# Attention layers: the last tile's transposes moved between two halves of an earlier tile's weighing

## The diff under test

On TensorE the last tile's transposes leave the place between the weighing of tiles end-3 and end-2 and go between the key halves of tile end-3's weighing. VectorE makes the low part of tile end-2 ahead of the finish of tile end-3, as it did already for the last tile. GpSimd makes its low part of the last tile before the norm constants of tile end-3 and not after them. ScalarE's exponential waits for the low parts of two tiles before, and only the rounded high part still waits for that tile's weighing. The same work is done with the same instructions.

```diff
@@ gpsimd
                 for g in range(l * T, (l + 1) * T):
-                    if g + 1 < (l + 1) * T:
+                    if g + 2 < (l + 1) * T:
                         p_low(g + 1)
                     if g > l * T:
                         affine(g - 1)
+                    if g + 3 == (l + 1) * T:
+                        p_low(g + 2)
                     norm_consts(g)
@@ scalar, exps(g)
                     if g >= 2 and h == 0:
-                        act.wait_ge(out_full, g - 1)
+                        act.wait_ge(prob_low_1, g - 1)
+                        act.wait_ge(prob_low_2, 2 * (g - 1))
                     act.activation(prob[g % 2][:, half, :], ps_t[:, h * HALF:(h + 1) * HALF].rearrange("p (t n) -> p t n", n=P),
                                    ACT.Exp).then_inc(exp_done, 1)
                 for h in range(2):
                     half = slice(h * T // 2, (h + 1) * T // 2)
                     act.wait_ge(exp_done, 2 * g + h + 1)
+                    if g >= 2 and h == 0:
+                        act.wait_ge(out_full, g - 1)
                     act.activation(prob_hi[g % 2][:, half, :], prob[g % 2][:, half, :], ACT.Copy).then_inc(prob_high, 1)
@@ tensor
-            def weigh(g):
+            def weigh(g, keys=range(T)):
...
-                for k in range(T):
+                for k in keys:
...
-                mm.then_inc(out_full, 1)
+                if keys[-1] == T - 1:
+                    mm.then_inc(out_full, 1)
...
                 for g in range(first, end):
                     if g + 2 < end:
                         scores(g + 2)
-                    if g + 1 < end:
+                    if g + 2 < end:
                         turn(g + 1)
                     if g >= end - EARLY and l + 1 < L:
                         fill(l + 1, g - end + EARLY)
-                    weigh(g)
+                    if g == end - 3:
+
+                        weigh(g, range(T // 2))
+                        turn(end - 1)
+                        weigh(g, range(T // 2, T))
+                    else:
+                        weigh(g)
@@ vector
-                    if g == end - 2:
+                    if end - 3 <= g < end - 1:
                         p_low(g + 1)
                     finish(g)
-                    if g < end - 2:
+                    if g < end - 3:
                         p_low(g + 1)
                     statistics(g)
```

## The program it belongs to

```python
# L2 (weights folded in the kernel)             # L3, twice
Q, K, V = x @ Wq, x @ Wk, x @ Wv                q, kk = x @ Wq.T + bq, x @ Wk.T + bk
sc = where(adj == 0, -inf, Q K^T * scale)       scores = where(mask, -1e10, q kk^T / SCALE)
w = softmax(sc)                                 attn = where(mask, 0, softmax(scores))
y = x + (w @ V) @ Wo + bo                       ctx = (attn @ x) @ Wc.T
x = layer_norm(y, gamma, beta)                  x = layer_norm(x + ctx, ln_g, ln_b)
```

## The kernel as it stood

| | us |
|---|---|
| median of 3 runs | 484.18 (482.42 to 484.68) |
| the profiled execution's own time | 484.54 |
| its span, slowest core | 482.7 (cores 476.7 to 482.7) |
| TensorE matmul busy | 444.1 (92%) |
| VectorE busy | 358.8 (74%) |
| ScalarE busy | 274.3 (57%) |
| GpSimd busy | 163.5 (34%) |

### One profiled run, no edit

The page is one execution under the profiler, slowest core; times in us unless marked ns, Lnnn a source line. Parts: engine busy times, 40 slices in busy tenths (PEclk is TensorE's granted clock), DMA queues, the critical chain, the costliest instruction groups (busy, mean ns, idle before and its releaser), DMA issues. The chain is left out here.

```text
span 482.7 us, 9791 instructions; the slowest of 8 cores (476.7 to 482.7 us)
## 1 busy us (share of the span) xinstructions
PE 444.1 (92%) x3784; PEld 390.9 (81%) x3784; DVE 358.8 (74%) x742; ACT 274.3 (57%) x472; POOL 163.5 (34%) x271
## 2 busy tenths in 40 slices
PE   7797899999999999999889997999989999899994
PEld 6695677888788778798868996899988899788983
DVE  5675989899899977866656886568846887668773
ACT  2235989898888887536054653444344454436460
POOL 2110350111011101120001773246881288703886
PEclk9797999999999999999999998999999999999999
DMA  7299801101109110420063212200000000000001
GB/s 167 83 194 211 196 1 45 47 10 37 45 22 285 58 28 23 164 85 0 9 206 126 88 43 53 80 1 1 0 1 1 1 1 1 0 1 3 22 23 44
DMA packets 17966, 29.08 MB, mean 60 GB/s; under 512 B 3448, under 2 KB 13056, under 8 KB 17920
## 3 DMA queue, kind: packets, MB, share of 16 engines
q1 hardware_dynamic: 17904, 28.46, 21.6%
q10 hardware_dynamic: 16, 0.00, 0.0%
HBM read 21.11 MB, written 1.05 MB: 46 GB/s over the span
## 5 line engine op out<-in xcount | busy, mean ns | idle before, releaser
L1567 DVE CUSTOM_DVE_ANT_0 heads_score<-heads_ps_s,bias_bias 128x1024 f32<-128x1024 f32 x64 | 77.8, 1217 | 10.5 <-PE heads_ps_s L1458 10.5
L1396 ACT ACTIVATE heads_prob<-heads_score,heads_row_min 128x1024 f32<-128x1024 f32 x64 | 73.5, 1149 | 16.1 <-DVE heads_row_min L1567 14.4
L1484 PEld LDWEIGHTS heads_ps_t<-ident,heads_prob 128*128 128x128 f32 x512 | 58.8, 142 | 23.1 <-ACT heads_prob L1396 10.7
L1484 PE MATMUL heads_ps_t<-ident,heads_prob 128*128 128x128 f32 x512 | 69.2, 278 | 7.1 <-DVE heads_attT_lo L1587 2.5
L371 PE MATMUL att_ps_o<-v_hi,att_prob_hi 128*128 128x258 f32 x192 | 56.3, 293 | 3.9 <-DVE att_y L549 2.2
L341 ACT ACTIVATE att_prob<-att_ps_t 128x512 f32<-128x512 f32 x48 | 26.1, 596 | 55.8 <-PE att_ps_t L443 55.8
L957 POOL TENSOR_TENSOR bias_bias<-bias_bias,bias_edges 128x1024 f32<-128x1024 f32 x8 | 19.1, 2389 | 111.9 <-DVE bias_bias L943 111.9
L272 POOL TENSOR_TENSOR att_prob_lo<-att_prob,att_prob_hi 128x256 fp32r<-128x256 f32 x48 | 34.8, 745 | 57.4 <-ACT att_prob_hi L346 57.4
L372 PE MATMUL att_ps_o<-v_lo,att_prob_hi 128*128 128x258 f32 x192 | 54.2, 282 | 0.0
L373 PE MATMUL att_ps_o<-v_hi,att_prob_lo 128*128 128x258 f32 x192 | 54.0, 282 | 0.0
L1458 PE MATMUL heads_ps_s<-k_stack,q_stack 96*128 96x512 f32 x128 | 46.8, 449 | 2.9 <-PEq L980 2.5
(11 more groups left out here) (333 smaller groups left out, 1140.2 us busy)
## 6 DMA issues: line engine op xcount, KB each, us to landing
bias_bias<-adj SPq DMA_DIRECT2D x8, 512.0 KB, 4.1
mask<-adj SPq DMA_DIRECT2D x4, 1024.0 KB, 5.9
dir_adj_sb<-adj_turned SPq DMA_DIRECT2D x8, 512.0 KB, 3.5
k_stack<-mask SPq DMA_DIRECT2D x6, 512.0 KB, 8.8
q_stack<-mask SPq DMA_DIRECT2D x6, 384.0 KB, 10.7
mask<-L_gnn_w SPq DMA_DIRECT2D x2, 1024.0 KB, 10.7
x_a<-x SPq DMA_DIRECT2D x4, 256.0 KB, 5.3
out<-x_a SPq DMA_DIRECT2D x8, 128.0 KB, 1.7
```

Source lines behind the costliest of these rows:

```text
L1396: act.activation(prob[n % 2][:], score[n % 3][:], ACT.Exp, bias=row_min[n % 3][:], scale=-1.0, accum_out=sums[g % 3][:, h:h + 1]).then_inc ...
L1484: mm = pe.transpose(bank("turn", n, k)[:, c * P:(c + 1) * P], prob[n % 2][:, at:at + P], ident[:])
L1567: dve.tensor_tensor_reduce(score[n % 3][:], ps_s[n % 2][:], bias.bias[g % 2][:], 1.0, 3.0e38, ALU.add, ALU.min, row_min[n % 3][:]).then_in ...
```

## Forecast, written ahead of the run

TensorE was taken to bound the attention layers, the change acting only at layer ends; 0.75 (third) + 0.75 (second) + 0.3 (first) gave +1.8 us, 484.2 to 486.0 us, with 8 chances in 10 for 484.2 to 487.4 us.

## Measured

New time over old: 1.0091, so slower.

| | before | after |
|---|---|---|
| median, us | 484.43 (4 runs) | 489.45 (4 runs) |
| ratio | | 1.0091, 95% interval 1.0055 to 1.0127 |
| profiled execution's span, slowest core | 482.7 | 484.6 |
| attention stage, per core | 170.9 to 171.1 | 174.3 to 174.5 on six cores, 175.9 and 176.1 on two |

The change makes the kernel slower by 0.9%, about 4.4 us (0.0091 x 484.4; by the interval 2.7 to 6.2 us). One disturbed run of each kernel stands in these medians; the ratio leaves it out.

The account below looks back on a forecast made before the run.

Parts of the forecast that it names:

- Slower, because the transposes find the shifted scores not ready: Second and third layers' ends: TensorE stands some 0.7 us mid-weighing until the last tile's scores are shifted.
- 1.95 us against 1.89, no gain: Third layer's end: 1.15 us gap plus 0.8 us of transposes moved into the weighing, against 1.89 us for transposes and wait.
- The tail after the last weighing stays as it is: Layers' ends: the stretch after the last weighing was claimed unchanged, adding nothing to the time.
- The second layer "about the same" as the third, 0.75 us: Second layer's end: claimed to lengthen by about as much as the third layer's, +0.75 us.
- The first layer +0.3 us from GpSimd's low part ahead of the norm constants: First layer's end: 1.43 us low part precedes norm constants on the next layer's chain, costing 0 to 0.5; summed as +0.3.
- a gain of 0.1 us: First layer's end: twice as many score products, shifted scores ready about in time, so TensorE gains perhaps 0.1 us.
- The way to the other side: Layer ends: scores ready at the half, no stall, boundary chains start sooner, time 482.8 us; no separate chance stated.

## Review

### Why the prediction was right in its direction and wrong in its size

**The main cause.** The kernel was full of TensorE work at the place where the transposes stood: they ran while VectorE read the finished sum out of the one PSUM bank, a gap that has to be there in any order. Moved between the halves of the weighing they cost their whole time (with the split alone 0.8 us in the first layer, where nothing else is lost), in the two later layers they wait for scores that are not shifted yet (0.64 us each), and the gap stands empty. With this split alone, GpSimd and VectorE in their old orders and ScalarE's waits as changed, the attention stage grows from 171.0 to 174.6 us and the kernel is slower by a ratio of 1.0080 (1.0058 to 1.0102), against 1.0091 for the whole change.

GpSimd's new order is a second cost: alone it makes the stage 173.0 us and the ratio 1.0043 (1.0028 to 1.0059). The two overlap and do not add up: with VectorE's new order and ScalarE's changed waits in every kernel, the stage, on cores whose clock holds, is 170.2 us without either, 173.7 with the split, 173.0 with GpSimd's order and 174.4 with both. Without either the ratio is 0.9986 (0.9972 to 1.0). With the split alone undone and GpSimd's new order kept, the ratio is 1.0089 (1.006 to 1.0118), no measurable gain: the stage is 1.5 us shorter where the clock holds, but TensorE stands longer at the layer boundaries and in the profiled execution its clock fell on five of the eight cores.

**Slower, because the transposes find the shifted scores not ready: right.** Forecast was a stall of about 0.7 us inside the weighing in the second and third layers and hardly any in the first. The trace shows waits of 0.48 us in just those two. The first layer's half weighing, which meets no wait, takes 1.53 us; in the third layer that would end at 465.27 + 1.53 = 466.80 us, and the transposes start at 467.44, so 0.64 us are lost. With the transposes after six key blocks in place of four, where the scores are ready, the second and third layers' ends are 0.65 and 0.70 us shorter.

**"1.95 us against 1.89, no gain" for the exchange of gap and transposes: a term mis-sized.** The gap without transposes was taken as 1.15 us, from where VectorE's read ended before. It measured 1.48 us (from the weighing's last slot to the next one's first product), where 1.89 us less the transposes' 0.79 us would be 1.10; and the broken weighing with the transposes in it needs about 0.14 us more. Most of the 0.38 us between 1.48 and 1.10 is in one small instruction: after the change a 128x1 product between the reciprocal and the read starts while GpSimd applies its offset, and ends with it at 470.7 us on core 1. It takes 0.49 us; before, at the same place on core 2, it took 0.16. After, and then before:

```profile
469.96 0.72 POOL L299 TENSOR_TENSOR x_a<-x_a,att_w_beta_row 128x256 f32<-128x256 f32 x1
...
470.22 0.49 DVE L555 TENSOR_TENSOR att_inv<-att_inv,att_has_key 128x1 f32<-128x1 f32 x1
```

```profile
467.89 0.16 DVE L543 TENSOR_TENSOR att_inv<-att_inv,att_has_key 128x1 f32<-128x1 f32 x1
```

So the time from a weighing's start to the next one's grows by 0.64 + 0.14 + (1.48 - 1.10) = 1.16 us and not by 0.75. The third layer's end grew by 1.12 us, since 0.15 us are won at the next weighing and 0.11 us lost behind the last one.

**"The tail after the last weighing stays as it is": wrong by little here.** From the start of the last weighing to the third layer's last instruction it took 9.22 us in place of 9.11. With GpSimd's new order alone it took 9.68, and with the split alone 9.11, so it is GpSimd's order that lengthens it.

**The second layer "about the same" as the third, 0.75 us: the step was too short.** It grew by 1.46 us. The same 1.16 us are in it, and about 0.45 us of longer wait at the boundary (1.70 us from the last transposes to the next layer's first product, 1.23 before), less 0.15 us won at the next weighing. The prediction followed GpSimd's chain to the next layer in the first layer only.

**The first layer +0.3 us from GpSimd's low part ahead of the norm constants: right mechanism, too small.** The end grew by 0.85 us, the wait from 1.01 to 1.86 us. With GpSimd's order put back it measured 14.18 us, as before (14.12), and with GpSimd's new order alone 14.92. What was missed is that the low part first waits: its rounded input may only be written when the weighing of tile end-3 is over. So GpSimd takes it up at 351.00 us, works 1.94 us on it, and then stands again for the normalisation before it can go on. That the rest of the change does next to nothing there, as forecast (a gain of 0.1 us), is in part luck: VectorE's earlier low part takes 0.86 us off this end (13.26 us with both other orders undone), and the split puts 0.92 us on it (14.18).

**Not foreseen: the granted clock.** On two of the eight cores the clock fell after the longer stand, which made the first boundary's following stretch 17.25 us in place of 15.7, so 1.5 us on those cores. The time is that of the slowest core, and the layer ends' 3.4 us alone would be a ratio of 1.007. Measured was 1.0091; that the difference comes from the drops fits, but the interval (1.0055 to 1.0127) doesn't prove it.

**The sum.** Forecast 0.75 + 0.75 + 0.3 = 1.8 us and 486.0 us; the three ends measured 1.12 + 1.46 + 0.85 = 3.4 us, with 1.5 us more on some cores, and the time was 4.4 us up. The way to the other side, scores ready in time and most of 1.7 us won, didn't come: the scores are not ready, and VectorE's earlier low part alone, with TensorE's and GpSimd's orders as before and ScalarE's waits as changed, shortens the stage by 0.8 us only.

### What to carry to other kernels

A wait that a profile charges to one producer may hide a second one right behind it: before the low part was made earlier, the bank's read ended 0.8 us ahead of it, and more than that could not be won. Work that stands in an unavoidable gap costs nothing there; before moving it, ask what fills the gap afterwards and whether its inputs are ready at the new place. When a helper engine's queue is reordered, follow both chains that pass through it to the next stage's first instruction: here 1.4 us of low part pushed ahead of norm constants lengthened both boundaries by 0.8 us when nothing else was changed.

### What the runs showed of the hardware

**The clock after a short stand.** At the 32 boundaries between attention layers (of three profiled kernels) where TensorE stood 1.85 to 2.45 us, the granted clock fell on 13; at the other 96 boundaries of the eight profiles, with waits of 0.6 to 1.82 us, it fell on none. The stand alone doesn't settle which core falls: of two cores of the changed kernel one stood 1.86 us and had 0.62 of its clock in the next 2.5 us, the other stood 1.85 us and had all of it. A fall cost 1.5 us each time: 17.2 to 17.3 us from the boundary to the layer's first transposes in place of 15.7. TensorE's timeline on core 1 of the changed kernel after such a stand:

```profile
360.55 0.63 PE L378 MATMUL att_ps_p<-xT_hi,att_w_wq_lo 128*128 128x512 f32 x1
360.98 0.63 PE L376 MATMUL att_ps_p<-xT_hi,att_w_wq_hi 128*128 128x512 f32 x1
...
363.52 0.40 PE L376 MATMUL att_ps_t<-xT_hi,att_w_wk_hi 128*128 128x512 f32 x1
363.76 0.40 PE L377 MATMUL att_ps_t<-xT_lo,att_w_wk_hi 128*128 128x512 f32 x1
```

The products of 512 columns start 0.43 us apart at first (1.2 GHz) and 0.24 us apart once the clock is back (2.4 GHz). The Trainium skill, page "TensorE: Matmul & The Clock Gate", section "Wait — 56ns, not 53.3ns?", gives 426.7 ns cold and 215.7 ns warm for such products. The trace agrees with the first; the second is a little shorter than the 0.24 us measured here, and the measurement holds.

**VectorE and GpSimd slow each other.** Low parts made at the same time took 1.24 us on VectorE and 1.87 us (two of them) on GpSimd, in place of about 0.75 and 1.43. And the 128x1 product of VectorE (`att_inv<-att_inv,att_has_key`) ends with the GpSimd instruction in whose course it starts. In the eight profiles, all cores, it started 923 times while a GpSimd instruction of 128x256 was running. Where that had 0.2 us or more left (240 times, up to 0.68 us), the product took what was left and 0.01 to 0.02 us more; in the other 683 it took 0.16 us. So how long it takes depends on the moment at which it starts. The Trainium skill, page "GPSIMD Engine Reference", section "1. Specifications", says that GpSimd's interfaces to SBUF are shared with VectorE and that VectorE instructions with two SBUF inputs contend for them. These are such instructions, and the trace agrees.
